# The tail of an encoder and feed-forward kernel: who copies the last down product, and who measures segment 2's variance

## What was changed

VectorE copies segment 3's down product, ahead of segment 1's output. ScalarE loads the table right after segment 2's copy, squares segment 2's centred values from PSUM with a sum over the features for each token, and makes the scale from these sums. VectorE's statistics are left for segment 3 alone. New semaphores order the moved steps.

```diff
         def pe_out_tokens(s):
-            pe.wait_ge(yf_done, s + 1)
+            if s < SEGS - 1:
+                pe.wait_ge(yf_done, s + 1)
+            else:
+                pe.wait_ge(yf_last, 1)
...
-        def act_ry(s):
-            act_rsqrt(ry, sc(mv, s)[:, :, 1], 1.0, yag_done, lny_done, ry_done, s, SPT)
+        def dve_y_last():
+            dve.wait_ge(y_mm, SEGS - 1)
+            dve.tensor_copy(yf[:, seg(SEGS - 1)], bank(YLAST[SEGS - 1])[:, 0:SEG]).then_inc(yf_last, 1)
+
+        def act_y_squares():
+            act.wait_ge(yt_mm, SPT + 1)
+            for n, c in enumerate(seg_chunks(SPT)):
+                last = act.activation(sq[:, xcols(c)], yt(c), ACT.Square, accum_out=ssy[:, n:n + 1])
+            last.then_inc(ysq_done, 1)
+
+        def act_ry_sums():
+            act.wait_ge(ysq_done, 1)
+            act.activation(sc(ry, SPT), ssy[:, :], ACT.Ln, bias=EPS_LN, scale=1.0 / D).then_inc(lny_done, 1)
+            act.wait_ge(lny_done, 1)
+            act.activation(sc(ry, SPT), sc(ry, SPT), ACT.Exp, scale=-0.5).then_inc(ry_last, 1)
+
+        def act_ry_last():
+            act.wait_ge(yag_done, SEGS - 1)
+            act.activation(sc(ry, SEGS - 1), sc(mv, SEGS - 1)[:, :, 1], ACT.Ln, bias=EPS_LN).then_inc(lny_done, 1)
+            act.wait_ge(lny_done, 2)
+            act.activation(sc(ry, SEGS - 1), sc(ry, SEGS - 1), ACT.Exp, scale=-0.5).then_inc(ry_last, 1)

         def dve_out(s):
-            dve.wait_ge(ry_done, s + 1)
+            if s < SPT:
+                dve.wait_ge(ry_done, s + 1)
+            else:
+                dve.wait_ge(ry_last, s - SPT + 1)
...
 # ScalarE's list
                 act_y(2)
-                act_y(3)
                 act.preload_act_table_set("natural_log_exp_and_others")
-                act_ry(2)
-                act_ry(3)
+                act_y_squares()
+                act_ry_sums()
+                act_ry_last()
...
 # VectorE's list
                 dve_out(0)
+                dve_y_last()
                 dve_out(1)
-                dve_y_stats(2)
-                dve_y_stats(3)
+                dve_y_stats(3, first=1)
                 dve_out(2)
                 dve_out(3)
```

More of the change, by code:

```diff
@@ L93, in encoder_ffn @@
         ssu, ssx, nmean = (sb(n, [P, TC]) for n in ("ssu", "ssx", "nmean"))
+        ssy = sb("ssy", [P, SC])
         ahi, alo = sb("ahi", [P, KB, T], F32R), sb("alo", [P, KB, T], F32R)
@@ L162, in encoder_ffn @@
         h2_mm, g2hi_done, g2_done, g2lo_done = sems("h2_mm g2hi_done g2_done g2lo_done")
+        ysq_done, yf_last, ry_last = sems("ysq_done yf_last ry_last")
         y_mm, yf_done, yt_mm, yst_done, yag_done, vy_done, lny_done, ry_done, ob_done, stored = sems(
@@ L1134, in pe_out_tokens, with dve_y_stats @@
             last.then_inc(yt_mm, 1)
-        def dve_y_stats(*segs):
-            dve_token_stats(segs, yt, st, mv, yt_mm, yst_done, yag_done)
+        def dve_y_stats(*segs, first=0):
+            dve_token_stats(segs, yt, st, mv, yt_mm, yst_done, yag_done, first)
         def pool_ry(t):
             pool_rsqrt(ry, mv, slice(t * TC, (t + 1) * TC), yag_done, SPT * (t + 1), vy_done, t + 1, ry_done, SPT)
-        def act_ry(s):
-            act_rsqrt(ry, sc(mv, s)[:, :, 1], 1.0, yag_done, lny_done, ry_done, s, SPT)
+        def dve_y_last():
+            dve = nc.vector
+            dve.wait_ge(y_mm, SEGS - 1)
+            dve.tensor_copy(yf[:, seg(SEGS - 1)], bank(YLAST[SEGS - 1])[:, 0:SEG]).then_inc(yf_last, 1)
+        def act_y_squares():
+            act = nc.scalar
+            act.wait_ge(yt_mm, SPT + 1)
[3 more added lines that the diff above has]
+        def act_ry_sums():
+            act = nc.scalar
+            act.wait_ge(ysq_done, 1)
[3 more added lines that the diff above has]
+        def act_ry_last():
+            act = nc.scalar
+            act.wait_ge(yag_done, SEGS - 1)
+            act.activation(sc(ry, SEGS - 1), sc(mv, SEGS - 1)[:, :, 1], ACT.Ln, bias=EPS_LN).then_inc(lny_done, 1)
+            act.wait_ge(lny_done, 2)
+            act.activation(sc(ry, SEGS - 1), sc(ry, SEGS - 1), ACT.Exp, scale=-0.5).then_inc(ry_last, 1)
         def dve_out(s):
             dve = nc.vector
-            dve.wait_ge(ry_done, s + 1)
+            if s < SPT:
+                dve.wait_ge(ry_done, s + 1)
+            else:
+                dve.wait_ge(ry_last, s - SPT + 1)
             for c in seg_chunks(s):
```

## The program it belongs to

```python
# x: (8, 1024, 128); four encoder layers (linear attention, 512-wide relu FFN), then a gated FFN
x = x + _layernorm(encoder(_layernorm(x)))
h = silu(tlin(n, w1)) * tlin(n, w2)          # n = _layernorm(x), hidden width 512
h = gelu(tlin(h, h1))
h = gelu(tlin(h, h2))
y = tlin(h, w3)                              # back to width 128: the "down" product
return x + _layernorm(y)                     # eps 1e-5
```

## Baseline

| | before |
|---|---|
| time, median of 3 runs | 179.32 us (178.64 to 180.07) |
| the profiled execution's time | 178.64 us |
| its span, slowest core | 176.9 us |
| spans of the 8 cores | 175.8 to 176.9 us |
| TensorE busy | 167.7 us, 95% |
| VectorE busy | 139.2 us, 79% |
| ScalarE busy | 127.9 us, 72% |
| table load behind the last copy | 1.28 us |
| stores of the output | 4 of 128 KB, 1.8 us from issue to landing |

### One profiled run, no edit

One profiled execution on the slowest core, in us unless ns is written; L12 is line 12 of the kernel. 1 busy time (PEld: TensorE's weight loads), 2 busy tenths in 40 slices (PEclk: granted clock), 3 DMA queues, 4 the chain that ended last, 5 costly groups with the idle time before them and its releaser, 6 DMA issues.

```text
span 176.9 us, 3158 instructions; the slowest of 8 cores (175.8 to 176.9 us)
## 1 busy us (share of the span) xinstructions
PE 167.7 (95%) x988; PEld 143.7 (81%) x988; DVE 139.2 (79%) x352; ACT 127.9 (72%) x321; POOL 80.9 (46%) x111
## 2 busy tenths in 40 slices
PE   7899999999999999999999989999899999999990
PEld 7777987888987989887989866999777678888890
DVE  6678978878888898988898978897899484566374
ACT  2377856886986796886787876657692389999572
POOL 2365625876584877584737553500378220000030
PEclk9999999999999999999999999999999999999999
DMA  4799934000005000000000000000000000000002
GB/s 100 208 266 345 285 99 163 5 0 2 0 11 167 6 0 0 0 6 0 0 0 4 0 0 2 0 4 0 6 0 0 0 0 4 0 0 0 2 29 94
DMA packets 2905, 7.98 MB, mean 45 GB/s; under 512 B 452, under 2 KB 1220, under 8 KB 2760
## 3 DMA queue, kind: packets, MB, share of 16 engines
q1 hardware_dynamic: 2744, 7.75, 14.9%
q10 hardware_dynamic: 144, 0.02, 0.1%
HBM read 7.25 MB, written 0.52 MB: 44 GB/s over the span
## 4 chain that ended last, share of the span: by engine, by line
PE 80%; DVE 8%; DMA 3%; ACT 3%; issue 2%; POOL 2%; DVEq 0%; POOLq 0%; ACTq 0%
PE bank L918 9%; PE bank L923 9%; PE bank L593 8%; PE bank L699 5%; PE bank L700 4%; PE bank L649 4%; PE bank L708 4%; PE bank L658 4%; PE bank L622 4%; PE bank L624 4%; PE bank L623 4%; PE bank L677 4%; PE bank L581 4%; DMA vec<-vecs 3%; PE bank L616 2%
## 5 line engine op out<-in xcount | busy, mean ns | idle before, releaser
L341 POOL TENSOR_TENSOR hlo<-hf,hhi 127x256 fp32r<-127x256 f32 x28 | 20.6, 741 | 11.3 <-DVE hf L334 10.3
L529 POOL TENSOR_TENSOR wlo<-wall,whi 128x512 fp32r<-128x512 f32 (+1 forms) x12 | 14.3, 1194 | 15.4 <-ACT whi L439 15.4
L460 ACT ACTIVATE bank<-bank 128x256 f32<-128x256 f32 x32 | 11.7, 365 | 11.3 <-PE bank L593 10.8
L393 DVE SCALAR_TENSOR_TENSOR alo<-bank,ahi 128x512 fp32r<-128x512 f32 x32 | 19.7, 681 | 0.1
L502 ACT ACTIVATE ahi<-bank 128x512 fp32r<-128x512 f32 x32 | 16.5, 604 | 3.6 <-PE bank L708 3.6
L593 PE MATMUL bank<-sq,ones 128*128 128x256 f32 x64 | 18.8, 395 | 0.2 <-ACT sq L454 0.2
L324 DVE TENSOR_TENSOR hhi<-xc,bank 127x256 fp32r<-127x256 f32 x32 | 13.4, 419 | 6.7 <-ACT bank L465 6.4
L699 PE MATMUL bank<-hhi,whi 128*128 128x256 f32 x64 | 16.9, 300 | 0.1
L516 POOL TENSOR_TENSOR sq<-xc 128x256 f32<-128x256 f32 x10 | 6.1, 612 | 23.6 <-PE bank L593 12.1
L622 PE MATMUL bank<-ahi,whi 128*128 128x256 f32 (+1 forms) x52 | 16.6, 318 | 0.0
L624 PE MATMUL bank<-alo,whi 128*128 128x256 f32 (+1 forms) x52 | 15.9, 306 | 0.0
(11 more groups left out here) (167 smaller groups left out, 500.7 us busy)
## 6 DMA issues: line engine op xcount, KB each, us to landing
fw<-fpack SPq DMA_DIRECT2D x1, 2816.0 KB, 18.2
wall<-wpack SPq DMA_DIRECT2D x3, 448.0 KB, 3.9
wall<-wpack SPq DMA_DIRECT2D x4, 320.0 KB, 6.5
xt<-x SPq DMA_DIRECT2D x2, 256.0 KB, 5.7
emb<-embed SPq DMA_DIRECT2D x2, 256.0 KB, 6.2
out<-ob SPq DMA_DIRECT2D x4, 128.0 KB, 1.8
wall<-wpack SPq DMA_DIRECT2D x1, 256.0 KB, 8.1
wall<-wpack SPq DMA_DIRECT2D x1, 192.0 KB, 5.3
```

The costliest lines, as they stand in the source:

```text
L341: engine.tensor_tensor(feats(hlo)[:, seg(s)], product, feats(hhi)[:, seg(s)], ALU.subtract).then_inc(lo_done[s], 1)
L393: dve.scalar_tensor_tensor(alo[:, m, tile(t)], bank(4 * t + m), 0.0, ahi[:, m, tile(t)], ALU.max, ALU.subtract).then_inc(rlo_done, 1)
L529: pool.tensor_tensor(wlo[:, l % 2, cols], wall[:, l % 2, cols], whi[:, l % 2, cols], ALU.subtract).then_inc(done, 1)
```

## Timing with the edit

Run time stayed within half a per cent, down by 0.44%.

| | before | after |
|---|---|---|
| time, median of 22 runs each | 179.00 us | 178.24 us |
| ratio to before, 95% interval | | 0.9956 (0.9938 to 0.9975) |
| the profiled execution's time | 178.64 us | 178.22 us |
| its span, slowest core | 176.9 us | 176.4 us |
| last down product ready, median of the 8 cores | 170.60 us | 170.41 us |

By the ratio the kernel is faster by 0.44%, 0.79 us of 179.00; the ratio leaves out three disturbed, slow executions (181.95 and 197.04 us of before, 181.77 of after).

What follows compares the result with a forecast made beforehand. TensorE bounds the kernel up to the tail, then a chain of small steps; the sooner table load less the squares' cost starts segment 2's output 0.33 us sooner, the whole gain, giving 179.0 us, within 178.1 to 179.8.

Steps and rivals of the forecast that it cites:

- the change acts after that: Ahead of the tail: TensorE bounds the kernel there, and the change acts only in the last 6 us.
- the tail's gain: Tail: segment 2's output starts 0.33 us sooner than at 173.55 us; this is the whole gain, 0.2%.
- ScalarE's copy, load and scale: Tail, old kernel: copy until 171.76 us, table load until 173.06, logarithm and exponential; VectorE's last outputs start only at 173.55.
- The squares' price: ScalarE behind the load: two squares to the exponential's end take 1.07 us, so segment 2's scale is ready at 173.2.
- VectorE's term: Tail from 171.38 us: copy 0.4, segment 1's output 0.56, one segment's statistics 0.78, ending near 173.15.
- two-sided sum: Tail: ScalarE has segment 2's scale at 173.2 us; VectorE must not become later than that, ending near 173.15.
- way to a slower kernel: Tail: squares make ScalarE load a table again, 1.28 us; output 0.95 us later, 180.3 us; slower by over 1%: chance 0.03.

## Review

### Why the time fell by more than the forecast

The kernel became 0.44% faster (0.25 to 0.62%), 0.79 us. The forecast was 0.33 us, from the tail alone, 179.0 us within 178.1 to 179.8; the time was 178.24 us. The sign and the range held, but that says little for the reasoning: the range is 1.7 us wide and holds the old kernel's time too, which is 179.00 over 22 runs (the forecast started from 179.32, the median of three). Two steps failed. The forecast put the work ahead of the tail at no change ("the change acts after that"), and there 0.33 us were gained. And it put the tail's gain at 0.33 us, which measured 0.17 to the end of the last output. In the total the second error hides a part of the first.

- **The main cause, the place of the buffers, about 0.3 us, was not in the forecast.** The diff reserves a buffer of 8 bytes in each partition ahead of the large buffers, and those then start 32 bytes later. With only this unused buffer added to the old kernel, the time from the 160th to the 900th of TensorE's 988 matmuls fell by 0.28 us (mean of eight cores) and the time by 0.43% (0.06 to 0.80%). With the change complete but this buffer reserved last, the layers were as before to 0.01 us, and the time 0.12% shorter, not clearly different from none (0.53% shorter to 0.30% longer). In this stretch TensorE is busy nearly without a break (124.3 of the 127 us from 29 to 156 us), and its matmuls of `alo` with `whi` went from a mean of 279 ns to 276.
- **That the tail was set by ScalarE's copy, load and scale was right.** In the old kernel the last two outputs waited for ScalarE's exponential, which stood behind a 1.28 us table load.
- **The squares' price was right.** Forecast 1.07 us from the first square to the end of the exponential, measured 171.81 to 172.90, 1.09; the scale was ready 1.83 us after the down product, forecast 1.82. No second table load came between. By the Trainium skill, "ScalarE: Activation LUTs", section "What ACT_TABLE_LOAD costs", a switch costs a load of about 1283 ns and a drain of about 1380 ns. The load agrees, 1.28 us; beside it these traces show no drain, since the load starts 0.01 us after the copy ends and the first square 0.02 us after the load. So here a switch cost 1.31 us, and that measurement counts.
- **VectorE's term was mis-sized.** The forecast counted copy, segment 1's output and segment 3's statistics as one unbroken row, done 1.77 us after the down product (its terms add up to 1.74). But the statistics need TensorE's products of the copied values, which take 0.72 us behind the copy, and VectorE sat idle 0.29 us for them; it was done at 2.01 us. So the outputs started 0.24 us sooner instead of 0.33, and segment 3's output had to wait for its own scale, which ScalarE makes from VectorE's statistics: the last output ended 0.17 us sooner. With one of the two squares left out the scale was ready 0.25 us sooner, and the outputs started at 1.92 us all the same.
- **Both halves of the change are needed, as the forecast's two-sided sum implied.** With the copy moved and the load early, but both variances left to VectorE, the last output ended 0.11 us later than before, and the time was the same (1.0001). With the squares on ScalarE, but the copy left there too, it ended 0.66 us later.
- **The forecast's way to a slower kernel, a second table load for the squares, did not come about:** behind segment 2's copy the trace has one load, and the squares, the logarithms and the exponentials follow it.

The parts together: 0.33 us in the layers and 0.17 us to the last output make 0.50; with the end of the span, which in the medians of the eight cores comes 0.26 us sooner after the down product, 0.59. The measured interval, 0.45 to 1.1 us, holds both; what the runs' 0.79 us has beyond them is not shown to be more than scatter. The last store's own time scatters: on the core where the span ends soonest it ends 5.54 us after the down product in the old kernel, 5.53 in the old kernel with the unused buffer, and 5.34 in the changed one. That is 0.20 us of gain, close to the last output's 0.17.

### What to carry to other kernels

When a step moves to another engine, lay out both engines from the moment of the common input, and put the round trip through the third engine between them: the new chain may go through it. A diff that reserves a buffer in the middle of the list moves all that follow, so a difference of some tenths of a per cent may come from there; reserve it last, or add it alone to the old kernel, before giving the gain to the instructions. Where spans scatter by a microsecond from the loads, count from an event behind them: here the eight cores then agree to 0.01 us in the steps of the tail, and to 0.3 us over the 740 matmuls.

### What the runs showed of the hardware that was not expected

The matmuls of `alo` with `whi` and of `ahi` with `wlo` (fp32r, 128x256) took 276 to 277 ns with these buffers starting at multiples of 64 bytes, and 278 to 279 ns with the same buffers at 32 bytes past one, in rows with no idle time between them; over the 740 matmuls from the 160th to the 900th the shift of the buffers came to about 0.3 us. The Trainium skill, "SBUF — State Buffer", section "Operand start alignment", asks of an fp32 operand that it start at a multiple of 4 bytes to be legal; both places are, and the runs show that they are not equally fast.

That a start at a multiple of 64 is the faster one is not shown as a rule, for two other groups went the other way. The matmuls of `alo` with `fhi` (128x512), whose buffers moved to multiples of 64 as well, took 396 to 397 ns before and 398 with the buffer alone. Those of `v` with `kp`, which moved from multiples of 64 to 32 bytes past them, did not get longer (278 ns before, 277 with the buffer alone). Which of a matmul's operands makes the difference, and whether it is the 64 bytes or the place relative to another buffer, was not tried.
